# Scan stage: the work of a pair placed anew over its 16 slots, and the carry product of each tile made by GpSimd

**Profile.** How to read it: one execution, slowest core, us unless ns; L and a number is a source line. 1 busy time by engine, 2 the same in 40 slices (tenths; PEclk the granted TensorE clock), 3 DMA queues, 4 the chain that set the end, 5 groups by cost and what they waited for, 6 DMA issues and landing times. The chain is left out here.

```text
span 1121.6 us, 11344 instructions
## 1 busy us (share of the span) xinstructions
PE 1037.4 (92%) x3344; PEld 589.0 (53%) x3344; DVE 743.1 (66%) x1075; ACT 732.8 (65%) x1424; POOL 613.7 (55%) x454
## 2 busy tenths in 40 slices
PE   7999999874999999999999999999999579999998
PEld 3458888531455354363463453553544334478886
DVE  5634444532679689689697797796896847244444
ACT  5568898577766567466666666665751035688886
POOL 0354444231758758668667487587587500644443
PEclk9999999985979789699699698797879869999999
DMA  6220211310102111111112111111112042102020
GB/s 193 76 76 1 86 43 52 94 60 0 58 38 75 49 48 57 57 54 60 50 45 74 41 57 58 38 75 45 50 56 101 12 152 76 54 23 86 1 95 10
DMA packets 28413, 66.65 MB, mean 59 GB/s; under 512 B 5344, under 2 KB 5600, under 8 KB 28096
## 3 DMA queue, kind: packets, MB, share of 16 engines
q1 hardware_dynamic: 28352, 65.92, 17.2%
HBM read 63.42 MB, written 2.49 MB: 59 GB/s over the span
## 5 line engine op out<-in xcount | busy, mean ns | idle before, releaser
L1236 DVE TENSOR_TENSOR_SCAN h<-decay,ps_m 128x1024 f32<-128x1024 f32 x128 | 292.5, 2285 | 8.6 <-PE ps_m L817 4.2
L817 PE MATMUL ps_m<-g,su 80*128 80x512 f32 x512 | 291.1, 701 | 4.9 <-DVE h L1236 4.9
L973 ACT ACTIVATE decay<-delta,aneg 128x256 f32<-128x256 f32 x512 | 213.3, 496 | 0.9
L437 POOL TENSOR_TENSOR hidden_low_f<-hidden_f,hidden_high_f 128x512 fp32r<-128x512 f32 x96 | 123.8, 1290 | 164.0 <-ACT hidden_f L397 164.0
L1094 POOL TENSOR_TENSOR hc_for_vector<-h,cb 128x1024 f32<-128x1024 f32 x64 | 152.4, 2381 | 108.2 <-DVE u L1165 78.9
L1094 POOL TENSOR_TENSOR hc_for_pe<-h,cb 128x1024 f32<-128x1024 f32 x64 | 150.3, 2349 | 70.3 <-DVE carry_in L1254 37.8
L817 PEld LDWEIGHTS ps_m<-g,su 80*128 80x128 f32 x512 | 105.9, 219 | 139.9 <-issue 129.8
L535 DVE TENSOR_TENSOR hidden_low_f<-ps_f,hidden_high_f 128x512 fp32r<-128x512 f32 x96 | 66.4, 692 | 141.0 <-ACT ps_f L394 140.7
L1066 POOL TENSOR_TENSOR g<-kern,bt 64x512 f32<-64x512 f32 x128 | 136.3, 1066 | 15.9 <-ACT bt L947 14.1
L828 PE MATMUL ps_m<-hc_for_pe,ident 128*128 128x256 f32 x512 | 131.7, 407 | 0.0
L828 PEld LDWEIGHTS ps_m<-hc_for_pe,ident 128*128 128x128 f32 x512 | 106.4, 208 | 44.5 <-issue 31.2
(11 more groups left out here) (139 smaller groups left out, 1586.0 us busy)
## 6 DMA issues: line engine op xcount, KB each, us to landing
cb<-c_scratch SPq DMA_DIRECT2D x64, 512.0 KB, 3.5
gates_spread_f<-g_scratch SPq DMA_DIRECT2D x64, 256.0 KB, 4.7
w_f<-in_w SPq DMA_DIRECT2D x32, 256.0 KB, 6.0
x_res<-in_x SPq DMA_DIRECT2D x4, 256.0 KB, 3.5
x_scratch<-x_res SPq DMA_DIRECT2D x4, 256.0 KB, 4.6
decay<-in_conv_w SPq DMA_DIRECT2D x1, 1024.0 KB, 7.8
decay<-x_scratch SPq DMA_DIRECT2D x1, 1024.0 KB, 6.4
out_x<-a SPq DMA_DIRECT2D x4, 256.0 KB, 5.2
```

Of the source, the lines that this page charges most:

```text
L437: pool.tensor_tensor(hl[:, q % RING, :], hf[:, q % RING, :], hh[:, q % RING, :].bitcast(F32), ALU.subtract)\
L817: mm = pe.matmul(ps[:, 2 * et + b, :], su[c % 2][:, et * 128:(et + 1) * 128], g[c % 2][:, b * NS // 2:(b + 1) * NS // 2, :], start=True, s ...
L973: act.activation(decay[:, half, et, :, n, :], delta[:, et, half * HL:(half + 1) * HL].rearrange("p (c t) -> p c t", t=CH), ACT.Exp, scale= ...
L1236: dve.tensor_tensor_scan(h[un % HR][:, :, :].rearrange("p n t -> p (n t)"), decay[:, half, et, ch, :, :].rearrange("p n t -> p (n t)"), ps ...
```

**Old kernel.**

- median of 3 runs: 1124.26 us (1124.22 to 1125.22)
- the profiled execution's own time / its span: 1123.43 us / 1121.6 us
- busy, TensorE (PE): 1037.4 us, 92%
- busy, VectorE (DVE) / ScalarE (ACT) / GpSimd (POOL): 743.1 / 732.8 / 613.7 us
- scans (DVE L1236), 128: 292.5 us, 2285 ns each
- product with C (POOL L1094), 128: 302.7 us, 2381 and 2349 ns each
- kernel of v (POOL L1066), 128: 136.3 us, 1066 ns each
- mean granted TensorE clock: 0.897

**Task.**

```python
x = x + 0.5 * _L0_ffn_ref(_layernorm(x, axis=-1), ...)
x = x + _L0_attn_ref(_layernorm(x, axis=-1), ...)   # for i in range(2): x = x + _block(_rmsnorm(x, norm_w[i]), ...)
x = x + 0.5 * _L0_ffn_ref(_layernorm(x, axis=-1), ...)

def _block(x, in_w, cw, cb, xp_w, dtw, dtb, a_log, dp, ow):
    B, L, _ = x.shape
    xz = jnp.einsum('bld,ed->ble', x, in_w)
    xb, z = jnp.split(xz, 2, axis=-1)
    xc = lax.conv_general_dilated(xb.transpose(0, 2, 1), cw[:, None, :], ..., feature_group_count=D_INNER)
    xb = jax.nn.silu((xc + cb[None, :, None]).transpose(0, 2, 1))
    dbc = jnp.einsum('ble,re->blr', xb, xp_w)
    delta = dbc[..., :DT_RANK]
    Bm = dbc[..., DT_RANK:DT_RANK + D_STATE]
    Cm = dbc[..., DT_RANK + D_STATE:]
    delta = jax.nn.softplus(jnp.einsum('blr,er->ble', delta, dtw) + dtb)
    dA = jnp.exp(delta[..., None] * -jnp.exp(a_log))
    mi = ALPHA * delta[..., None] * Bm[:, :, None, :] * xb[..., None]
    def scan_fn(carry, inp):
        h, v = carry
        dA_t, mi_t, C_t = inp
        v = BETA * v + mi_t
        h = dA_t * h + v
        y_t = jnp.einsum('ben,bn->be', h, C_t)
        return ((h, v), y_t)
    h0 = jnp.zeros((B, D_INNER, D_STATE), dtype=x.dtype)
    _, ys = lax.scan(scan_fn, (h0, h0), ...)
    y = ys.transpose(1, 0, 2) + dp * xb
    y = y * jax.nn.silu(z)
    return jnp.einsum('ble,de->bld', y, ow)
```

**Change tried.** GpSimd instead of VectorE makes the carry product, ahead of its product with C in the same slot. The rest is an order: convolution taps of the next pair begin in slot 15 of the pair before; the products for dt and C come in slot 3, dt's second product in slot 5, the B products (now into the bank of the output) in slot 7, the gate products in slots 8 and 10. The gated output of the last pair comes in slots 1 and 2 on VectorE, and behind the reduction. Softplus of tile 1 has its own buffers (`sz` and `u` of the pair). ScalarE's decays are dealt to the slots anew. `PE_FROM` is (0, 0), so that the slots that VectorE reduces are 8 to 15 as before. The diff, cut to its core:

```diff
-            mask, log = sg[0], sg[1]
             gate_sig_of = (quad, sg[0])
+
+            def log1p_buffers(i, et):
+                if et == 0:
+                    return line[:, :], quad[:, :], sg[0][:, :], sg[1][:, :]
+                return sz[i % 2][:, 0, :], sz[i % 2][:, 1, :], u[i % 2][:, 0, :], u[i % 2][:, 1, :]
+
...
                     def b_products(i):
                         pe.wait_ge(s_xb, i * ET + ET)
+                        if i >= 2:
+                            pe.wait_ge(s_res, i - 1)
                         for k in range(NC):
                             for et in range(ET):
-                                mm = pe.matmul(front[1][0:CH, k * NS:(k + 1) * NS], xb[i % 2][:, et, k * CH:(k + 1) * CH],
+                                mm = pe.matmul(bank_y[0:CH, k * NS:(k + 1) * NS], xb[i % 2][:, et, k * CH:(k + 1) * CH],
                                                wi(i, "xp", et * XW + 32 + NS, NS), start=(et == 0), stop=(et == ET - 1))
                         mm.then_inc(s_bp, 1)
 
                     def dt_product(i, et):
-                        pe.wait_ge(s_xpc, i * 3 + 2 + et)
+                        pe.wait_ge(s_xpc, i * 3 + 2)
                         pe.matmul(front[et], wi(i, "dt_w", et * 128, 128, R), dtr, start=True, stop=True).then_inc(s_dtp, 1)
 
                     def gate_product(i, et):
-                        pe.wait_ge(s_delta, i * ET + et + 1)
+                        pe.wait_ge(s_sd, (i * ET + et) * 2 + 1)
...
+                    inner_taps(1, 0, 0, 3)
+
+                    summed = {9: (0, 7), 10: (7, 9), 11: (9, 15), 12: (15, 18), 13: (18, 25), 14: (25, 29), 15: (29, 32)}
...
                             if more and k == 0:
-                                inner_taps(n, 0, 0, 2)
+                                inner_taps(n, 0, 3, 4)
+                                inner_taps(n, 1, 0, 1)
                             if more and k == 1:
-                                inner_taps(n, 0, 2, 4)
-                                inner_taps(n, 1, 0, 1)
-                            if more and k == 2:
-                                inner_taps(n, 1, 1, 3)
+                                inner_taps(n, 1, 1, 4)
                             if more and k == 3:
-                                inner_taps(n, 1, 3, 4)
+                                dt_c_product(n)
                             if i and k == 4:
                                 out_product(i - 1)
                             if more and k == 5:
-                                dt_c_product(n)
-                                b_products(n)
-                            if more and k == 6:
                                 dt_product(n, 0)
                                 dt_product(n, 1)
-                            if more and k == 9:
+                            if more and k == 7:
+                                b_products(n)
+                            if more and k == 8:
                                 gate_product(n, 0)
-                            if more and k == 12:
+                            if more and k == 10:
                                 gate_product(n, 1)
+                            if i + 2 < PAIRS and k == 12:
+                                mean_square(i + 2)
                             if k in summed:
                                 sum_states(i, *summed[k])
-                            if i + 2 < PAIRS and k == 13:
-                                mean_square(i + 2)
+                            if i + 2 < PAIRS and k == 15:
+                                inner_taps(i + 2, 0, 0, 3)
...
                         if et == 0:
-                            act.wait_ge(s_r, i * ET + ET)
+                            act.wait_ge(s_r, i * ET + 1)
                         else:
-                            act.wait_ge(s_delta, i * ET + ET)
...
                     def softplus(i, et):
                         bank, bias = front[et], wi(i, "dt_b", et)
+                        lin, quadratic, mask, log = log1p_buffers(i, et)
+                        if i:
+                            act.wait_ge(s_da, (i * 2 - 1) * ET * NS + (et + 1) * NS)
...
-                        if i * ET + et:
-                            act.wait_ge(s_delta, i * ET + et)
-                        act.activation(line[:, :], bank, ACT.Identity, scale=-LINE_A, bias=1.0)
-                        act.activation(quad[:, :], bank, ACT.Square, scale=QUAD_S, bias=sq_bias[:, 0:1]).then_inc(s_fac, 1)
+                        if et == 0 and i:
+                            act.wait_ge(s_delta, i * ET - 1)
+                        elif i >= 2:
+                            act.wait_ge(s_op, i - 1)
+                        act.activation(lin, bank, ACT.Identity, scale=-LINE_A, bias=1.0)
+                        act.activation(quadratic, bank, ACT.Square, scale=QUAD_S, bias=sq_bias[:, 0:1]).then_inc(s_fac, 1)
                         if et == 0:
                             act.wait_ge(s_xb, i * ET + ET)
...
-                    second = [6, 6, 6, 5, 5, 4]
-                    first = {8: 2, 9: 4, 10: 5, 11: 5, 12: 5, 13: 5, 14: 6}
...
-                            if more and k in (1, 3):
-                                inner_sigmoid(n, k // 2)
-                            if more and k == 5:
-                                copy_x_products(n)
+                            if more and k == 0:
+                                inner_sigmoid(n, 0)
+                            if more and k == 1:
+                                inner_sigmoid(n, 1)
+                            if more and k == 3:
+                                copy_dt_c(n)
                             if k < len(second):
                                 decays(i, 1, sum(second[:k]), sum(second[:k + 1]))
-                            if more and k in (6, 8):
-                                softplus(n, (k - 6) // 2)
-                            if more and k == 10:
+                            if more and k == 5:
+                                softplus(n, 0)
+                            if more and k == 6:
+                                softplus(n, 1)
+                            if more and k == 8:
+                                copy_b(n)
+                            if i + 2 < PAIRS and k == 9:
+                                squares(i + 2)
+                            if more and k == 9:
                                 gate_sigmoid(n, 0)
-                            if i + 2 < PAIRS and k == 11:
-                                squares(i + 2)
-                            if more and k == 13:
+                            if more and k == 11:
                                 gate_sigmoid(n, 1)
-                            if i + 2 < PAIRS and k == 13:
+                            if i + 2 < PAIRS and k == 12:
                                 rstd(i + 2)
...
-                            if k == 6:
+                            if k == 4:
+                                first_decays(i, 1, 0)
+                            if k == 7:
                                 first_decays(i, 1, 1)
+                            if more and k == 12:
+                                first_decays(n, 0, 0)
                             if more and k == 15:
                                 first_decays(n, 0, 1)
+                            if k + ET < UN:
+                                c2 = c + 1
+                                if c2 == HC:
+                                    pool.wait_ge(s_d0, i * 4 + 2 + et + 1)
+                                pool.wait_ge(s_scan, i * UN + k + 1)
+                                if i * (UN - ET) + k >= ET:
+                                    pool.wait_ge(s_cad, i * (UN - ET) + k - ET + 1)
+                                pool.tensor_tensor(carry_in[:, et, :], decay0[:, c2 // HC, et, c2 % HC, :], h[(i * UN + k) % HR][:, :, CH - 1], ALU.mult)\
+                                   .then_inc(s_ci, 1)
                             times_c(i, c, et)
-                            if k == 4:
-                                first_decays(i, 1, 0)
-                            if more and k == 12:
-                                first_decays(n, 0, 0)
                             if c < NC - 2:
...
+                        lin, _, mask, log = log1p_buffers(i, et)
                         dve.wait_ge(s_lm, i * ET + et + 1)
...
-                        dve.wait_ge(s_delta, i * ET + et + 1)
+                        dve.copy_predicated(log, mask.bitcast(mybir.dt.uint32), lin).then_inc(s_sd, 1)
+
...
+                        _, _, _, log = log1p_buffers(i, et)
+                        dve.wait_ge(s_sd, (i * ET + et) * 2 + 2)
+                        dve.tensor_tensor(delta[:, et, :], delta[:, et, :], log, ALU.add).then_inc(s_delta, 1)
...
+                    def make_u(i, et):
+                        dve.wait_ge(s_delta, i * ET + ET)
...
-                            if i and k in (2, 3):
-                                gated_output(i - 1, k - 2)
```

(146 more changed lines are left out.)

1 line of the change is left out of this document (removed).

**Effect.** Change in run time: +0.61%.

The changed kernel takes 1129.88 us (median of 9 runs, 1126.5 to 1142.18) against 1124.22 us (9 runs, 1120.18 to 1125.22): ratio 1.0061, 95% interval 1.0036 to 1.0086. It is slower by 0.6%. The profiled execution is the slowest of the nine (1142.18 us, span 1140.4 us), so its totals are somewhat above the median's. Times of experiments are medians, with the ratio to runs of the kernel before on the same chip.

The account below looks back on a forecast made before the run. VectorE, busy 64.4 of 78 us a pair, plus carry additions waiting for TensorE set the pace; 4.8 + 4 = 8.8 us a pair, 62 us over seven, less some 10 for GpSimd, gave 1072 us, between 1045 and 1104.

Parts of the forecast that it names:

- VectorE loses 4.8 us of carry products a pair, and the move hides on GpSimd, which has room: Carry product, seven pairs: leaving VectorE saves 4.8 us a pair; GpSimd, busy 55.2 of 78 us, should hide it.
- A carry late on GpSimd is the strongest way to a slower kernel: Carry queued on GpSimd: 0.35 us late in 112 slots (39 us), low clock 14 us more, 1143 us; slower: chance 0.09.
- The new order removes about 4 us of TensorE waits a pair, 28 us in all: Carry additions waiting for TensorE's v: earlier TensorE work removes an estimated 4 of 13.0 us a pair.
- The low clock in the middle of a pair may come again: Middle slots of a pair: little TensorE work remains, so the granted clock (0.50 there before) may fall again.

**Why the prediction was wrong.**

The forecast was 1072 us, the measured time 1129.88. **The main cause of the measured outcome**: taking the carry product off VectorE let GpSimd start its product with C at the end of the scan, beside VectorE's operations on two SBUF inputs, and these then wait for GpSimd. On the new order the move costs 38 us (1129.88 us against 1092.11 with the carry product on VectorE, behind those operations), more than the 31 us that the order gains. Two runs show the overlap to be the cause. With GpSimd's product held back in slots 1 and 2 alone, until the gating product there (y times the silu of z, on two SBUF inputs) is done, the changed kernel takes 1100.57 us, which is 29 of the 38 us. And with the carry product on VectorE and one change, its place in the slot (directly behind the scan instead of behind those operations), the same kernel takes 1183.36 instead of 1092.11 us. What the carry's move freed came back as longer operations of VectorE. Summed over the groups of lines of the gating product, skip (the input times a factor, added to y), predicated copy, delta, u and the softplus factors, 14 of each, these operations take about 43 us longer in the profiled execution than before (99.4 against 56.4; 67.5 with the new order alone), while the carry product gave back 39.3.

- *VectorE loses 4.8 us of carry products a pair, and the move hides on GpSimd, which has room.* This step failed. It read the carry product as a cost only. It was also a gate: it stood behind the gating product, the predicated copy, delta and u in VectorE's order, GpSimd's product waited for it, and so that product did not start beside them. The waits of the kernel before name it: in 450 us GpSimd's product for TensorE waited 24.7 us for the carry product. The move was booked at -34 us for seven pairs, less 10 us for GpSimd; put alone into the kernel before, it cost 52 us (1175.75 us, ratio 1.0456).
- *A carry late on GpSimd is the strongest way to a slower kernel.* The side was right and the mechanism wrong. The additions of the carry waited 87.9 us, 87.8 of them for TensorE, and GpSimd's carry product itself waited for scans.
- *The new order removes about 4 us of TensorE waits a pair, 28 us in all.* This was close. With the new order alone and the carry product on VectorE behind those operations the kernel took 1092.11 us (ratio 0.9737), 31 us less, and the wait for TensorE of the additions of the carry fell from 90.6 us to 55.1.
- *The low clock in the middle of a pair may come again.* It did. In the median run the mean granted clock was 0.899, about that of the kernel before (0.897), against 0.924 to 0.932 in the runs with the new order alone. The silu that TensorE's products for dt and C wait for stands behind the gating product, and TensorE was idle for 5.72 us there, against 3.33 with the new order alone. In the profiled execution the clock was 0.50 from 549 to 564 us, after an earlier low spell; with the new order alone it was low in two 5 us windows and then 1.00. That the longer gap made the longer spells is not shown: with GpSimd's product held in six slots the gap was 2.70 us, and the mean clock still only 0.899 to 0.904.

A rule that bears on the failed step is in the Trainium skill, page "SBUF — State Buffer", section "Who interferes with whom": a VectorE instruction with two SBUF inputs contends with a GpSimd instruction that reads SBUF, and whichever issues first has the shared ports for its whole length while the other blocks. The trace agrees for VectorE as the second: its gating product started 0.36 us behind a GpSimd product of 2.53 us and ended 0.54 us after it, 2.71 us instead of 0.69. The page also says that on trn2 a reduction never contends; here it took 1194 ns after the change and 1208 before.

What stays open: with GpSimd held in all six slots that have such operations the kernel took 1114.6 us, 14 us more than with the hold in two, although VectorE was busy less (713.4 against 721.5 us). Both lie above the new order alone, by 22 and 8 us, although VectorE was busy longer there (740.0 us); what was shorter there is the additions' wait for TensorE (55.1 us, against 98.3 and 81.6 with the holds). So a part of the move's cost is not VectorE's longer operations: it shows as TensorE's product v coming later, and why was not isolated. With the hold in six slots two pairs in a row took 74.0 and 83.0 us after the same gap of 2.70 us, with a longer spell of the low clock in the second; what tips a pair into it was not isolated.

**What to carry to other kernels.**

Before a small instruction is moved to an idle engine, ask who waits for it and what its old place kept apart: here 39 us of carry products were also the gate that kept GpSimd out of VectorE's operations on two SBUF inputs. Judge the two parts of such a change one at a time; the order alone gained 31 us and the move alone lost 52. Where a move is wanted, try to hold the other engine first in the few slots where the overlap delays something that a third engine waits for: here the hold in two slots gave more than in six (1100.57 against 1114.6 us), for a reason left open, and neither came down to the order without the move (1092.11 us).

**What the runs showed of the hardware that was not expected.**

The stretch hits not only the plain product of two tensors (692 to 2722 ns when the carry alone was moved) but also the predicated copy with data and mask in SBUF (736 to 2479 ns) and the product-and-add with one scalar per partition (514 to 1864 ns), both in the run with the carry first on VectorE. The scan, whose second input lies in PSUM, stayed at 2285 to 2287 ns in every run read here.

The length of one gap in TensorE's work did not tell how long a pair takes. With the same gap of 2.70 us two pairs in a row took 74.0 and 83.0 us, the second with a longer spell of the low clock (GpSimd held in six slots). From the second to the seventh pair of the profiled executions, the changed kernel took 77.3 to 84.7 us a pair, with gaps of up to 5.7 us, and the new order alone 69.1 to 75.0 us, with gaps of up to 3.3 us.
